# The scalings of a fused convolution and attention kernel: moved from VectorE to ScalarE, with the softmax sums going the other way

## The chip, the cores and the metric

The kernel runs on all 8 NeuronCores of one Trainium2 chip. Each core gets the same program and all 32 images, in an order that puts its own four images last. The metric is the device time in microseconds of the slowest core, as the median of several executions.

Engine names in what follows: PE is TensorE, DVE is VectorE, ACT is ScalarE, POOL is GpSimd, SP is SyncE.

## What is computed

The input is 32 images of 128 channels by 48 x 48. Two blocks with residuals follow each other, each behind a group normalisation over the whole image (32 groups of 4 channels):

```python
x = x + conv(gn(x), ...)        # 1x1 conv 128->32, a 3x3 depthwise conv whose taps are made from the image, 1x1 conv 32->128
x = x + attention(gn(x), ...)   # Nystrom attention, 8 heads of 16, 64 landmarks, 6 pseudo-inverse steps, a 33-tap residual conv
...
col = abs_x.sum(axis=-1)
row = abs_x.sum(axis=-2)
z = jnp.swapaxes(x, -1, -2) / (jnp.max(col) * jnp.max(row))   # a maximum over ALL images and heads
```

The starting value of the pseudo-inverse divides by maxima over all 32 images. So every core runs the convolution block, and the landmark softmax behind it, for all 32 images, and only then attention for its own four.

## The kernel before

The program has three phases one after another: `phase_conv` (the convolution rounds, 0 to about 372 us of the profiled execution), `phase_pinv` (to about 440 us) and `phase_attention` (to the end). The change touches `phase_conv` alone.

`phase_conv` is a software pipeline. Each engine runs `one(t)` for t = -3 to 30 in an order written out by hand, and a `last_rounds` of its own for t = 31; engines meet only through semaphores. An engine takes its instructions strictly in the order of its list, so one that waits holds up all that stand behind it. Round t works on several images at once: t + 3 is loaded, squared on ACT (`image_square`) and its maxima taken on DVE; t + 2 gets its mean and its normalisation; t + 1 goes through the first 1x1 conv and the 3x3 conv; t goes through the last 1x1 conv and the residual, which gives image t of x1; t - 1 has x1 summed and squared; t - 2 has x1 normalised at the landmarks; t - 3 goes through the landmark scores and their softmax.

One group normalisation serves two images per round: PE multiplies the sums of image t + 2 (of x) and of t - 2 (of x1) by a group matrix (`group_stats`, L829), DVE turns them into means and variances (`statistics`, L402), POOL raises the variance plus epsilon to -0.5 (`rstd`, L286, into `r2`), and `r2` then scales two things: the 32 columns of 1x1 weights of image t + 2 (`wcs`) and the 64 landmark sums of image t - 2 (`xl`). Before, both are done by DVE in `scale` (L433), the second with the mean taken off in the same instruction. `wcs` is used by PE in `select` (L843) and in `f_chunk` (L797), `xl` in `landmarks` (L857).

The list of each engine for one full round, in words:

- POOL (`one`, L364): `spread_keys` of image t - 3, which spreads the landmark keys `qk` over the heads (`kbd`, L298) and waits for ACT's copy of them; `x1_half_1`, a first pairwise sum of x1 of image t - 1 (L278); `rstd` (L289); then waits for DVE's two scalings (`n_xs`, `l_xl`, L377 and L379); `x1_half_2` (L284); `image_half`, the pairwise sum of image t + 3 (`hx`, L271); `normalise`, the softmax of image t - 3 (L304), which waits for DVE's reciprocal.
- ACT (`one`, L754): `image_mean` of t + 2 (from `hx`, L623), `x1_mean_` of t - 2 (L635), three `f_out` of t + 1 (L645, out of PSUM), `x1_square` of t - 1 (L630), `softmax_exp` of t - 3 (four exponentials with an accumulated sum each, L671), `y_out` (L653), `image_square` of t + 3 (L618), `y_out`, `dynamic_weights` (L658), `landmarks_out` of t - 2 (the copy into `qk`, L663).
- DVE (`one`, L573): two `residual` (L399), `statistics` with `centre`, one of three `maxima` (L431), `scale`, `score_max` (L469), two more `residual`, `landmark_sums` (L459), `tap_factors` (L445), `softmax_factor` (L471), the other two `maxima`.

`spread_keys(t - 3)` of round t needs the `qk` that ACT writes at the end of its round t - 1, since `landmarks_out` there works on the same image.

## Time and profile before

| | |
|---|---|
| median of three executions | 706.33 us (706.16, 706.33, 723.34) |
| the profiled execution | 705.82 us |
| its span on the slowest core (core 4) | 704.0 us; the 8 cores lie between 699.2 and 704.0 |
| mean granted clock of TensorE, core 4 | 0.991 |
| busy share of the span | PE 89%, DVE 76%, ACT 76%, POOL 52% |

The time of the profiled execution is its span plus 1.8 us around it. A row of a timeline gives the start of an instruction in us from the span's start, its length, its engine, line and operation, what it writes and reads, and in brackets how long the engine had stood idle before it and which instruction ended that idleness. Rows of ACT and DVE overlap a little: the next instruction starts before the record of the one ahead ends, so what one instruction costs its engine is read from start to start. An ACT instruction that also accumulates a sum along its row is followed by a small one that reads the sum out (ACTIVATION_READ_ACCUMULATOR).

### The profile page before, as it was taken

The numbers are of one execution on the slowest core, as the hardware profiler recorded it, in microseconds if no ns is written. First come the engines' busy times: TensorE is split into PE (matmuls) and PEld (weight loads), VectorE is DVE, ScalarE is ACT, GpSimd is POOL, SyncE is SP. The second block draws the span as 40 slices with busy tenths as digits, with TensorE's granted clock in tenths as the row PEclk, the third lists the DMA queues.
The fourth block names the chain that finished last, engine by engine and source line by source line (L and its number), as shares of the span: only waits on it lengthen the run. The fifth ranks groups of instructions, "written<-read, shape, count | busy, mean of one in ns | idle before, by whom it ended". The sixth has DMA issues, their size and how long they took to land. (4 is left out here: it accounts for less than half of the span.)

```text
span 704.0 us, 18279 instructions; the slowest of 8 cores (699.2 to 704.0 us)
## 1 busy us (share of the span) xinstructions
PE 624.2 (89%) x7020; PEld 356.9 (51%) x7052; DVE 535.4 (76%) x1141; ACT 532.0 (76%) x1189; POOL 364.1 (52%) x341
## 2 busy tenths in 40 slices
PE   0899899889999999999697998799989998999896
PEld 0444444444444444445456888554554455445532
DVE  2598888888889888886566999568656865685568
ACT  3589999999999999998574987756575657565643
POOL 2389888988889888896632542032203220322002
PEclk9999999999999999999899999999999999999999
DMA  8433323362233322300000000000010001001001
GB/s 254 154 137 135 130 86 125 137 193 95 111 137 135 134 92 114 136 1 2 1 1 0 1 2 1 3 1 2 17 54 1 1 27 45 2 1 42 28 3 68
DMA packets 8086, 45.96 MB, mean 65 GB/s; under 512 B 704, under 2 KB 3008, under 8 KB 3520
## 3 DMA queue, kind: packets, MB, share of 16 engines
q1 hardware_dynamic: 8000, 44.79, 18.1%
q8 instruction: 57, 0.93, 0.6%
q14 instruction: 29, 0.24, 0.1%
HBM read 40.07 MB, written 4.72 MB: 64 GB/s over the span
## 5 line engine op out<-in xcount | busy, mean ns | idle before, releaser
L825 PE MATMUL PS<-c_FP,c_Wd 128*64 128x288 f32 x768 | 108.1, 416 | 0.7 <-ACT c_FP L645 0.7
L399 DVE SCALAR_TENSOR_TENSOR X<-PS,c_bias_o,XV 128x576 f32<-128x576 f32 x128 | 98.2, 802 | 2.1 <-PE PS L794 2.1
L271 POOL TENSOR_TENSOR c_hx<-XV 128x1152 f32<-128x1152 f32 x32 | 86.4, 2700 | 2.3 <-DVE c_wcs L438 2.0
L431 DVE TENSOR_REDUCE c_raw<-XV 128x3 f32<-128x768 f32 x96 | 86.9, 930 | 0.0
L1505 DVE TENSOR_REDUCE M<-PS 128x8 bf16<-128x512 f32 x72 | 46.4, 686 | 47.6 <-remote 44.8
L812 PE MATMUL PS<-XV,c_wcs 128*32 128x384 f32 (+1 forms) x768 | 78.3, 498 | 1.1 <-ACT c_FP L645 0.2
L278 POOL TENSOR_TENSOR c_sum<-X 128x1152 f32<-128x1152 f32 x31 | 71.0, 2290 | 4.9 <-issue 4.6
L618 ACT ACTIVATE junk<-XV 128x2304 bf16<-128x2304 f32 x32 | 68.8, 2151 | 3.2 <-DMA XV<-in_x 1.9
L825 PEld LDWEIGHTS PS<-c_FP,c_Wd 128*64 128x64 f32 x768 | 52.0, 137 | 35.3 <-ACT c_FP L645 3.4
L645 ACT ACTIVATE c_FP<-PS,c_fb 128x384 f32<-128x384 f32 x96 | 53.8, 607 | 17.4 <-PE PS L812 17.3
L1457 POOL TENSOR_TENSOR X<-X,Z 128x384 f32<-128x384 f32 x23 | 23.0, 1001 | 82.9 <-ACT Z L1670 82.9
L630 ACT ACTIVATE junk<-X 128x2304 bf16<-128x2304 f32 x31 | 65.5, 2114 | 0.0
L1540 DVE RECIPROCAL rec<-PS 128x384 f32<-128x384 f32 x23 | 58.7, 2554 | 8.7 <-PE PS L1835 8.7
L1630 ACT ACTIVATE E<-PS 128x768 f32<-128x768 f32 x48 | 38.9, 823 | 34.2 <-PE PS L1809 34.2
L794 PE MATMUL PS<-c_Y,c_T 32*128 32x288 f32 x512 | 55.5, 447 | 0.0
L284 POOL TENSOR_TENSOR c_sum<-c_sum 128x576 f32<-128x576 f32 x31 | 40.7, 1312 | 25.5 <-DVE c_xl L443 24.8
L1622 ACT ACTIVATE E<-PS 128x1024 f32<-128x1024 f32 x36 | 36.9, 1025 | 14.9 <-PE PS L1743 14.8
L1330 POOL COPY VH<-XV 32x408 f32<-32x408 f32 (+1 forms) x24 | 11.9, 495 | 64.8 <-ACT XV L1652 63.3
L1111 POOL TENSOR_SCALAR V<-Q 128x512 f32<-128x512 f32 x24 | 20.1, 837 | 44.7 <-DVE Q L1172 22.7
L623 ACT ACTIVATE c_junkm<-c_hx 128x1152 bf16<-128x1152 f32 x32 | 38.8, 1212 | 0.7 <-POOL c_hx L271 0.7
L671 ACT ACTIVATE c_ex<-PS,c_nmx 128x64 f32<-128x64 f32 x120 | 35.9, 313 | 1.3 <-DVE c_nmx L469 1.1
L794 PEld LDWEIGHTS PS<-c_Y,c_T 32*128 32x128 f32 x512 | 26.4, 183 | 19.3 <-issue 19.2
(232 smaller groups left out, 1489.4 us busy)
## 6 DMA issues: line engine op xcount, KB each, us to landing
XV<-in_x SPq DMA_DIRECT2D x32, 1152.0 KB, 5.9
out<-X SPq DMA_DIRECT2D x3, 1152.0 KB, 4.3
out<-X SPq DMA_DIRECT2D x1, 768.0 KB, 3.2
c_T<-in_tables SPq DMA_DIRECT2D x1, 609.5 KB, 10.5
TM<-in_skew SPq DMA_DIRECT2D x1, 512.0 KB, 8.8
TNP<-in_skew SPq DMA_DIRECT2D x1, 384.0 KB, 11.0
out<-X SPq DMA_DIRECT2D x2, 192.0 KB, 1.9
K<-in_consts SPq DMA_DIRECT2D x1, 377.0 KB, 8.1
```

What stands on the lines that cost most here:

```text
L271: p.tensor_tensor(hx[:], X[:, u % XRING, 0:N // 2], X[:, u % XRING, N // 2:N], ALU.add).then_inc(x_half, 1)
L278: p.tensor_tensor(sum1[:], seg[:, :, 0:SEG // 2], seg[:, :, SEG // 2:SEG], ALU.add)
L399: v.scalar_tensor_tensor(out_rows(X1[:, b % MINE, :], half, par), PS[:, O_BANK + par:O_BANK + par + 3:2, 0:YCOLS].rearrange("p h (i w) -> ...
L431: v.tensor_reduce(raw2[:, n % 2, KK * k:KK * (k + 1)], part, axis=AX.XY, op=ALU.max)
L618: a.activation(junk[:, int(u == 1)], src, ACT.Square, scale=N ** -0.5, accum_out=st[:, u % 2, 2:3])
L630: a.activation(sink, src, ACT.Square, scale=N ** -0.5, accum_out=st[:, b % 2, 3:4]).then_inc(x1_squared, 1)
L645: a.activation(FP[:, per * c:per * (c + 1), 1:WW + 1], PS[:, f_bank(c), F_COLS[c]].rearrange("p (i w) -> p i w", w=WW), ACT.Relu, bias=fb[ ...
L794: last = mm(PS[:, O_BANK + q, 0:YCOLS], wfz[rows, q, :], Y[rows, b % 2, YCOLS * half:YCOLS * (half + 1)], start=True, stop=True)
L812: last = mm(dst[:, WW * (first - per * c):WW * (last_ - per * c)], wcs[:, m % 2, :], rows[:, r0:r0 + 2 * (last_ - first) - 1:2, :], start= ...
L825: last = mm(PS[64 * h:64 * (h + 1), Y_BANK + half, Y_COLS], Wd[:, m % 2, 64 * dx:64 * (dx + 1)], FP[:, i0:i0 + 2 * per - 1:2, dx:dx + WW], ...
L1505: v.tensor_reduce(bass.AP(groups.tensor, groups.offset, [list(groups.ap[0]), [ROWS, PAIRS], [1, 2]]), PS[:, AUX[bank], :].rearrange("p (g ...
L1540: v.reciprocal(rec[:], PS[:, DEN_BANK, 0:CW]).then_inc(den_free, 1)
```

## The change

In the convolution rounds:

- ACT gets a new `factors(t)` between the three `f_out` and `x1_square`: it waits for `rstd` of its own round (`st_rstd`), multiplies the weights by `r2` into `wcs`, waits for `lcen` (`l_cen`) and multiplies it by `r2` into `xl`.
- DVE's `scale` goes. `statistics` instead writes the landmark sums less their mean into a new tile `lcen`, which needs no `r2`. What is left is `own_factors`, a wait for `st_rstd` and two small copies for the core's own images (t = 30 and 31 alone), and, in the last round, a `last_scale` that does what `scale` did. `gseg` is written in the last round alone.
- POOL's waits for `n_xs` and `l_xl` ahead of `x1_half_2` go.
- The exponentials no longer accumulate; DVE's `softmax_factor` adds them up with a reduction (128 x 256 to 128 x 4) and a drain ahead of the reciprocal. The pair of images of the last round keeps its accumulated sums.
- PE's `select` gets a wait for `n_centred`, which DVE gives once `XS` is written.

```diff
--- before.py
+++ after.py
@@ -162,7 +162,7 @@
 
         st = t_("st", [C, 2, 4])
         gm2, g2, v2, r2, mhalf = (t_(n, [C, 2]) for n in ("gm2", "g2", "v2", "r2", "mhalf"))
-        gseg = t_("gseg", [C, 1])
+        gseg, lcen = t_("gseg", [C, 1]), t_("lcen", [C, LM])
         raw2 = t_("raw2", [C, 2, TAPS])
         XS, nfb = t_("XS", [C, SLOTS_F, TR]), t_("nfb", [C, 1])
         T3 = t_("T3", [TR, 128])
@@ -373,10 +373,6 @@
                     x1_half_1(t - 1)
                 if here(t + 2) or here(t - 2):
                     rstd(t)
-                if here(t + 2):
-                    wait(n_xs, t + 3)
-                if here(t - 2):
-                    wait(l_xl, t - 1)
                 if here(t - 1) and t - 1 < B - 1:
                     x1_half_2(t - 1)
                 if here(t + 3):
@@ -403,13 +399,16 @@
 
                 dve.wait_ge(st_ps, turn(t))
                 v.tensor_copy(gm2[:], pS[:, 0:2])
-                v.tensor_scalar(gseg[:], pS[:, 1:2], float(SEG), None, ALU.mult)
+                if t == B - 1:
+                    v.tensor_scalar(gseg[:], pS[:, 1:2], float(SEG), None, ALU.mult)
                 if here(t + 2):
                     v.tensor_scalar(nfb[:], pS[:, 0:1], -1.0, None, ALU.mult)
                 v.drain()
                 v.scalar_tensor_tensor(g2[:], pS[:, 0:2], 1.0, gm2[:], ALU.mult, ALU.mult)
                 v.drain()
                 v.scalar_tensor_tensor(v2[:], pS[:, 2:4], EPS, g2[:], ALU.add, ALU.subtract).then_inc(st_var, 1)
+                if here(t - 2) and t < B - 1:
+                    v.scalar_tensor_tensor(lcen[:], pS[:, 1:2].to_broadcast([C, LM]), -float(SEG), lsum[:, t % 2, :], ALU.mult, ALU.add).then_inc(l_cen, 1)
                 if here(t + 2):
                     centre(t + 2)
 
@@ -420,7 +419,7 @@
                 v.tensor_tensor(spread, raw2[:, n % 2, :].rearrange("p (y x) -> p y x", y=KK).unsqueeze(1).to_broadcast([C, 2, KK, KK]),
                                 mean.unsqueeze(3).to_broadcast([C, 2, KK, KK]), ALU.subtract)
                 v.tensor_tensor(XS[:, :, 2 * KK:4 * KK], st[:, n % 2, 0:1].unsqueeze(2).to_broadcast([C, SLOTS_F, 2 * KK]),
-                                mean.to_broadcast([C, SLOTS_F, 2 * KK]), ALU.subtract)
+                                mean.to_broadcast([C, SLOTS_F, 2 * KK]), ALU.subtract).then_inc(n_centred, 1)
 
             def maxima(n, k):
 
@@ -430,17 +429,18 @@
                 part = X[:, n % XRING, side * WW * k:side * WW * (k + 1)].rearrange("p (r l c) -> p l r c", r=side, l=KK)
                 v.tensor_reduce(raw2[:, n % 2, KK * k:KK * (k + 1)], part, axis=AX.XY, op=ALU.max)
 
-            def scale(t):
-
-                n, l = t + 2, t - 2
-                dve.wait_ge(st_rstd, turn(t))
-                if here(n):
-                    v.tensor_scalar(wcs[:, n % 2, :], wc4[:, 0:CM], r2[:, 0:1], None, ALU.mult).then_inc(n_xs, 1)
-                if here(l):
-                    if l >= FIRST:
-                        v.tensor_copy(R2[:, l - FIRST:l - FIRST + 1], r2[:, 1:2]).then_inc(d_factors, 1)
-                        v.tensor_scalar(NM2[:, l - FIRST:l - FIRST + 1], gm2[:, 1:2], -1.0, r2[:, 1:2], ALU.mult, ALU.mult).then_inc(d_factors, 1)
-                    v.tensor_scalar(xl[:], lsum[:, l % 2, :], gseg[:], r2[:, 1:2], ALU.subtract, ALU.mult).then_inc(l_xl, 1)
+            def own_factors(t):
+
+                l = t - 2
+                if FIRST <= l:
+                    dve.wait_ge(st_rstd, turn(t))
+                    v.tensor_copy(R2[:, l - FIRST:l - FIRST + 1], r2[:, 1:2]).then_inc(d_factors, 1)
+                    v.tensor_scalar(NM2[:, l - FIRST:l - FIRST + 1], gm2[:, 1:2], -1.0, r2[:, 1:2], ALU.mult, ALU.mult).then_inc(d_factors, 1)
+
+            def last_scale(t):
+
+                own_factors(t)
+                v.tensor_scalar(xl[:], lsum[:, t % 2, :], gseg[:], r2[:, 1:2], ALU.subtract, ALU.mult).then_inc(l_xl, 1)
 
             def tap_factors(n):
 
@@ -471,6 +471,8 @@
             def softmax_factor(y):
 
                 dve.wait_ge(l_exp, y + 1)
+                v.tensor_reduce(SM[:, y, :], ex[:], axis=AX.X, op=ALU.add)
+                v.drain()
                 v.reciprocal(RC[:, y, :], SM[:, y, :]).then_inc(l_rc, 1)
 
             def column_max(j):
@@ -548,7 +550,7 @@
                 landmark_sums(t - 1)
                 values_out(1)
                 score_max(t - 3)
-                scale(t)
+                last_scale(t)
                 statistics_pair()
                 scale_pair()
                 values_out(2)
@@ -587,7 +589,7 @@
                 if here(t + 3):
                     maxima(t + 3, 0)
                 if chain:
-                    scale(t)
+                    own_factors(t)
                 if here(t - 3):
                     score_max(t - 3)
                 if here(t):
@@ -617,6 +619,15 @@
                 src = X[:, u % XRING, :]
                 a.activation(junk[:, int(u == 1)], src, ACT.Square, scale=N ** -0.5, accum_out=st[:, u % 2, 2:3])
 
+            def factors(t):
+
+                act.wait_ge(st_rstd, turn(t))
+                if here(t + 2):
+                    a.activation(wcs[:, t % 2, :], wc4[:, 0:CM], ACT.Copy, scale=r2[:, 0:1]).then_inc(n_xs, 1)
+                if here(t - 2):
+                    act.wait_ge(l_cen, t - 1)
+                    a.activation(xl[:], lcen[:], ACT.Copy, scale=r2[:, 1:2]).then_inc(l_xl, 1)
+
             def image_mean(u):
 
                 act.wait_ge(x_half, u + 1)
@@ -668,8 +679,7 @@
                 if y >= 1:
                     act.wait_ge(l_xs, y)
                 for p in range(PAIRS):
-                    last = a.activation(ex[:, p, :], pL[:, 256 + LM * p:256 + LM * (p + 1)], ACT.Exp, bias=nmx[:, p:p + 1],
-                                        accum_out=SM[:, y, p:p + 1])
+                    last = a.activation(ex[:, p, :], pL[:, 256 + LM * p:256 + LM * (p + 1)], ACT.Exp, bias=nmx[:, p:p + 1])
                 last.then_inc(l_exp, 1)
 
             def norm(c):
@@ -764,6 +774,8 @@
                 if here(t + 1):
                     for c in range(FCH):
                         f_out(t + 1, c)
+                if here(t + 2) or here(t - 2):
+                    factors(t)
                 if here(t - 1) and t < B:
                     x1_square(t - 1)
                 if here(t - 3):
@@ -843,6 +855,7 @@
             def select(n):
 
                 pe.wait_ge(n_xs, n + 1)
+                pe.wait_ge(n_centred, n + 1)
                 for q in range(SLOTS_F):
                     mm(pS[0:TR, 128 + CM * q:128 + CM * (q + 1)], XS[:, q, :], wcs[:, n % 2, :], start=True, stop=True)
                 for rows in quarters:
```

On ACT, one full round from the copy of the keys on (`c_qk` the keys, `c_junkm` and `c_junkl` throw-away outputs of the means, `c_FP` the feature maps, `c_ex` the exponentials, `c_r` is `r2`). Before:

```order
L663 COPY c_qk<-PS 128x128 [waits l_land]
L623 ACTIVATE c_junkm,c_st<-c_hx 128x1152 [waits x_half]
L635 ACTIVATE c_junkl,c_st<-c_lsum 128x64 [waits x1_sums]
L645 ACTIVATE c_FP<-PS,c_fb 128x8x48 [waits conv_ready,n_t,f_ready]
L645 ACTIVATE c_FP<-PS,c_fb 128x8x48 [waits f_ready] x2
L630 ACTIVATE junk,c_st<-X 128x2304 [waits resid]
L671 ACTIVATE c_ex,SM<-PS,c_nmx 128x64 [waits l_xs,l_max]
```

and now:

```order
L674 COPY c_qk<-PS 128x128 [waits l_land]
L634 ACTIVATE c_junkm,c_st<-c_hx 128x1152 [waits x_half]
L646 ACTIVATE c_junkl,c_st<-c_lsum 128x64 [waits x1_sums]
L656 ACTIVATE c_FP<-PS,c_fb 128x8x48 [waits conv_ready,n_t,f_ready]
L656 ACTIVATE c_FP<-PS,c_fb 128x8x48 [waits f_ready] x2
L626 ACTIVATE c_wcs<-c_T,c_r 128x32 [waits st_rstd]
L629 ACTIVATE c_xl<-c_lcen,c_r 128x64 [waits st_land]
L641 ACTIVATE junk,c_st<-X 128x2304 [waits resid]
L682 ACTIVATE c_ex<-PS,c_nmx 128x64 [waits l_xs,l_max]
```

Two instructions stand new between the last feature map and the square of x1, the first of them waiting for POOL's reciprocal root (`st_rstd`), the second for DVE's centred sums; the exponentials no longer write `SM`.

On POOL, one full round (`c_kbd` spread keys, `c_sum` the pairwise sums of x1, `c_r` the reciprocal root, `c_hx` the pairwise sum of the image, `XALL` the softmax). Before:

```order
L298 TENSOR_TENSOR c_kbd<-c_qk,c_pmask 128x512 [waits l_qk]
L278 TENSOR_TENSOR c_sum<-X 128x1152 [waits resid]
L289 TENSOR_TENSOR c_r<-c_v,c_mhalf 128x2 [waits st_var]
L284 TENSOR_TENSOR c_sum<-c_sum 128x576 [waits n_xs,l_xl,x1_sums]
L271 TENSOR_TENSOR c_hx<-XV 128x1152 [waits x_loaded3,x_mean]
L304 TENSOR_TENSOR XALL<-c_ex,RC 128x256 [waits l_rc]
```

and now:

```order
L298 TENSOR_TENSOR c_kbd<-c_qk,c_pmask 128x512 [waits l_qk]
L278 TENSOR_TENSOR c_sum<-X 128x1152 [waits resid]
L289 TENSOR_TENSOR c_r<-c_v,c_mhalf 128x2 [waits st_var]
L284 TENSOR_TENSOR c_sum<-c_sum 128x576 [waits x1_sums]
L271 TENSOR_TENSOR c_hx<-XV 128x1152 [waits x_loaded3,x_mean]
L304 TENSOR_TENSOR XALL<-c_ex,RC 128x256 [waits l_rc]
```

The order is the same; the second pairwise sum waits for `x1_sums` alone. The first row's wait for `l_qk`, which ACT's copy of the keys gives, is unchanged.

On DVE, one full round from the group means to the tap factors (`c_gm` means, `c_v` variances, `c_XS` the centred rows for the taps, `c_raw` maxima, `c_nmx` the score maxima, `X` the residual's output). Before:

```order
L405 COPY c_gm<-PS 128x2 [waits st_ps]
L406 TENSOR_SCALAR c_gseg<-PS 128x1
L408 TENSOR_SCALAR c_nfb<-PS 128x1
L410 SCALAR_TENSOR_TENSOR c_g<-PS,c_gm 128x2
L412 SCALAR_TENSOR_TENSOR c_v<-PS,c_g 128x2
L420 TENSOR_TENSOR c_XS<-c_raw,PS 128x2x3x3
L422 TENSOR_TENSOR c_XS<-c_st,PS 128x4x6
L431 TENSOR_REDUCE c_raw<-XV 128x3 [waits x_loaded2]
L438 TENSOR_SCALAR c_wcs<-c_T,c_r 128x32 [waits st_rstd]
L443 TENSOR_SCALAR c_xl<-c_lsum,c_gseg,c_r 128x64
L469 TENSOR_REDUCE c_nmx<-PS 128x4 [waits l_sim]
```

and now:

```order
L401 COPY c_gm<-PS 128x2 [waits st_ps]
L405 TENSOR_SCALAR c_nfb<-PS 128x1
L407 SCALAR_TENSOR_TENSOR c_g<-PS,c_gm 128x2
L409 SCALAR_TENSOR_TENSOR c_v<-PS,c_g 128x2
L411 SCALAR_TENSOR_TENSOR c_lcen<-PS,c_lsum 128x64
L419 TENSOR_TENSOR c_XS<-c_raw,PS 128x2x3x3
L421 TENSOR_TENSOR c_XS<-c_st,PS 128x4x6
L430 TENSOR_REDUCE c_raw<-XV 128x3 [waits x_loaded3]
L469 TENSOR_REDUCE c_nmx<-PS 128x4 [waits l_sim]
```

The two scalings and the wait for `st_rstd` are gone, `gseg` too, and one instruction that writes `c_lcen` stands right behind the variances.

## Rows read from the trace of the kernel before

**Rows 1.** Busy time by engine (count), granted clock, DMA share, GB/s, in two stretches

```profile
200.00:260.00 60.00, 55.71 (x630) 28.16 (x626) 53.40 (x144) 56.99 (x143) 51.68 (x37) 1.00 0.34 120
338.00:344.00 6.00, 3.80 (x24) 3.13 (x24) 4.12 (x17) 2.49 (x14) 0.98 (x2) 0.72 0.00 0
```

**Rows 2.** Group by line on ACT, 40 to 300 us: busy, mean; idle before, releaser

```profile
L645 ACT ACTIVATE c_FP<-PS,c_fb 128x384 f32<-128x384 f32 x81 | 45.2, 609 | 13.5 <-PE PS L812 13.5
```

**Rows 3.** Groups by line on POOL, the same stretch

```profile
L284 POOL TENSOR_TENSOR c_sum<-c_sum 128x576 f32<-128x576 f32 x27 | 35.4, 1313 | 22.8 <-DVE c_xl L443 22.2 <-DVE c_wcs L438 0.6
L298 POOL TENSOR_TENSOR c_kbd<-c_qk,c_pmask 128x512 f32<-128x512 f32 x25 | 26.2, 1047 | 3.7 <-ACT c_qk L663 3.6
```

**Rows 4.** Timeline of ACT, one round (start, length, work, idle before)

```profile
228.23 2.11 ACT L630 ACTIVATE junk<-X 128x2304 bf16<-128x2304 f32 x1
...
230.34 0.30 ACT L671 ACTIVATE c_ex<-PS,c_nmx 128x64 f32<-128x64 f32 x1
230.54 0.20 ACT L671 ACTIVATION_READ_ACCUMULATOR c_ex<-PS,c_nmx 128x1 f32 x1
230.63 0.31 ACT L671 ACTIVATE c_ex<-PS,c_nmx 128x64 f32<-128x64 f32 x1
...
234.40 0.31 ACT L663 COPY c_qk<-PS 128x128 f32<-128x128 f32 x1
234.54 1.23 ACT L623 ACTIVATE c_junkm<-c_hx 128x1152 bf16<-128x1152 f32 x1
...
237.54 0.58 ACT L645 ACTIVATE c_FP<-PS,c_fb 128x384 f32<-128x384 f32 x1 [0.50 <-PE PS L812]
238.02 2.11 ACT L630 ACTIVATE junk<-X 128x2304 bf16<-128x2304 f32 x1
```

**Rows 5.** Timeline of POOL, the same round

```profile
231.35 2.70 POOL L271 TENSOR_TENSOR c_hx<-XV 128x1152 f32<-128x1152 f32 x1
234.02 0.60 POOL L304 TENSOR_TENSOR XALL<-c_ex,RC 128x256 f32<-128x256 f32 x1
234.88 1.04 POOL L298 TENSOR_TENSOR c_kbd<-c_qk,c_pmask 128x512 f32<-128x512 f32 x1 [0.26 <-ACT c_qk L663]
236.08 2.28 POOL L278 TENSOR_TENSOR c_sum<-X 128x1152 f32<-128x1152 f32 x1 [0.16 <-issue]
238.33 0.70 POOL L289 TENSOR_TENSOR c_r<-c_v,c_mhalf 128x2 f32<-128x2 f32 x1
239.87 1.31 POOL L284 TENSOR_TENSOR c_sum<-c_sum 128x576 f32<-128x576 f32 x1 [0.84 <-DVE c_xl L443]
```

**Rows 6.** Timeline of DVE, the same round: first weight scaling, score maxima

```profile
239.06 0.24 DVE L438 TENSOR_SCALAR c_wcs<-c_T,c_r 128x32 f32<-128x32 f32 x1 [0.60 <-POOL c_r L289]
...
239.43 0.42 DVE L469 TENSOR_REDUCE c_nmx<-PS 128x4 f32<-128x256 f32 x1
```

**Rows 7.** Timeline of POOL, start of the program and rounds 1 and 2

```profile
10.04 2.67 POOL L271 TENSOR_TENSOR c_hx<-XV 128x1152 f32<-128x1152 f32 x1 [0.28 <-issue]
...
42.13 0.70 POOL L289 TENSOR_TENSOR c_r<-c_v,c_mhalf 128x2 f32<-128x2 f32 x1 [0.85 <-DVE c_v L412]
...
50.73 0.70 POOL L289 TENSOR_TENSOR c_r<-c_v,c_mhalf 128x2 f32<-128x2 f32 x1 [0.47 <-DVE c_v L412]
```

**Rows 8.** Timeline of ACT, the same stretches

```profile
12.74 1.16 ACT L623 ACTIVATE c_junkm<-c_hx 128x1152 bf16<-128x1152 f32 x1 [0.68 <-POOL c_hx L271]
...
42.72 2.11 ACT L630 ACTIVATE junk<-X 128x2304 bf16<-128x2304 f32 x1
...
51.15 2.11 ACT L630 ACTIVATE junk<-X 128x2304 bf16<-128x2304 f32 x1
```

**Rows 9.** Timeline of PE behind the last round

```profile
333.73 0.91 PE L906 MATMUL PS<-XV,W 128*128 128x384 f32 x2
...
339.76 0.25 PE L952 MATMUL PS<-c_st,K 128*32 128x8 f32 x8 [3.79 <-ACT c_junkl L635]
340.45 1.62 PE L906 MATMUL PS<-XV,W 128*128 128x384 f32 x2 [0.44 <-ACT XV L679]
```

More of the change, by code:

```diff
@@ L180, in phase_conv @@
         x_half, x_mean, x1_half, x1_sums, x1_mean, x1_squared = (s(n) for n in ("x_half", "x_mean", "x1_half", "x1_sums", "x1_mean", "x1_squared"))
-        st_ps, st_var, st_rstd = (s("st_" + n) for n in ("ps", "var", "rstd"))
+        st_ps, st_var, st_rstd, n_centred, l_cen = (s("st_" + n) for n in ("ps", "var", "rstd", "centred", "land"))
         n_xs, n_sel, n_t, n_wps, n_w = (s("n_" + n) for n in ("xs", "sel", "t", "wps", "w"))
```

## Prediction

> **What bounds the kernel now.** I read the busy time by stretch first. In the middle of the rounds ACT is busy for 57.0 of 60 us, PE for 55.7, DVE for 53.4, POOL for 51.7, at a granted clock of 1.00 [rows 1]. With four engines that full, the round is set by how they hand work to each other, so I went on to what each one waits for. ACT waits for one thing of weight: the third feature map, 13.5 us in 27 rounds, 0.50 each [rows 2]. POOL waits for DVE's scalings, 22.8 us in 27 rounds, some 0.84 each, and a little for ACT's copy of the keys [rows 3]. The change goes for the first of these two waits of POOL.
>
> The timelines then show who paces whom. From one square of x1 to the next ACT takes 238.02 - 228.23 = 9.79 us [rows 4], and only the 0.50 in it is idle. POOL starts spreading the keys at 234.88, and what ends its wait there is ACT's copy of the keys, which began at 234.40 [rows 4, 5]. So ACT runs through, and POOL is tied to ACT twice: it starts each round behind the copy of the keys, and waits 0.84 later on. POOL's own work would fit into 9.79 - 0.25 - (0.84 - 0.16) = 8.86 us (0.16 is the gap that the first pairwise sum shows too, and that stays) [rows 5]. POOL is thus not the engine whose wait makes the round long; without the wait for the scalings it would wait longer for the next keys.
>
> **The change part by part.**
>
> *POOL's wait goes.* This gains about 0.7 us on POOL in each round and nothing on the round: the pairwise sum of the next image is ready earlier for an ACT that shows no wait for it, and `normalise` ends earlier ahead of the same wait for `qk`. I cost it at 0. The cover is ACT's own list of 9.3 busy us; if that were shorter than POOL's 8.86, the gain would show.
>
> *ACT waits for the reciprocal root.* This is the term that decides. The root of a round ends on POOL at 238.33 + 0.70 = 239.03 [rows 5], while ACT before begins its square at 238.02 [rows 4]. ACT now has to stand still for 1.01 us, plus the hand-over from POOL, 0.03 where ACT waited for POOL at the start (10.04 + 2.67 = 12.71, start 12.74 [rows 7, 8]). And the root can't come earlier: ahead of it on POOL stand the spreading of the keys and the first pairwise sum, and these start at ACT's copy of the keys. A loop closes that wasn't there: ACT's factors, square, exponentials, two copies and the other square, the copy of the keys; then POOL's spreading, sum and root; then ACT's factors again. Behind the waiting instruction stand the square of x1, the exponentials, both `y_out` (PE's `out_half` waits for them), the loaded image's square, the dynamic weights and the copy of the keys, for which POOL waits.
>
> The loop, in one round: from the square to the copy of the keys 234.40 - 228.23 = 6.17 on ACT [rows 4]; from that copy to the end of the root 239.03 - 234.40 = 4.63 through POOL [rows 4, 5]; 0.03 for the hand-over; and the next two terms.
>
> *Two activations more on ACT.* No row shows a copy with a scale from a tile of 32 or 64 columns. Nearest is the exponential, also 64 columns with a tile operand: 0.20 from its start to that of the instruction behind it [rows 4]. From below, the copy of the keys, 128 columns without one, takes 0.14 start to start; from above, the whole record of an exponential, 0.30. I take 0.20 for `xl` and 0.17 for the smaller `wcs`, 0.37 in all, between 0.28 and 0.61.
>
> The Trainium skill's page "ScalarE: Activation LUTs", section "Rules for kernel authors", budgets about 0.3 us for each activation and 0.83 ns for each element of a row. That is an estimate of 0.68 us for the two, and by it the sum below would come out some 9 us higher, at 745. For the exponential it gives 0.35, and the row has 0.30 for the record but only 0.20 until the next starts [rows 4], so I keep the row.
>
> *Four sums less on ACT.* An exponential and its read-out together take 230.63 - 230.34 = 0.29, the read-out 0.09 of it [rows 4]. Four read-outs less are 0.36. The saving is 0 if what holds up the next exponential is the engine and not the read-out, and 4 x (0.29 - 0.14) = 0.60 if an exponential then goes as quickly as the copy of the keys. I take 0.36.
>
> *DVE.* It loses two scalings (0.37 start to start), `gseg`, and its wait of 0.60 for the root [rows 6]. It gets the reduction of the exponentials, as large as the score maxima at 0.42 [rows 6], a drain, and the centring, which I bound by the same 0.42 (from below by nothing). Loss and gain about cancel, and the wait that goes covers the rest: 0. What could be late next is the chain exponentials, sum, reciprocal, `normalise`, spreading. Before, 234.40 - 230.34 = 4.06 us lie between the first exponential and the copy of the keys; the chain needs 0.9 for the exponentials, up to 0.9 for sum, drain and reciprocal and 0.6 for `normalise` [rows 4 to 6]. Over a microsecond is left, so it costs nothing as long as DVE isn't over a microsecond behind.
>
> *PE* waits for `wcs` and for the centred rows. The rows are written before the root begins, and `wcs` comes 0.2 us after the root as before: 0.
>
> *The sum.* A round from round 3 on: 6.17 - 0.36 + 4.63 + 0.03 + 0.37 = 10.84, so 1.05 us more than 9.79. Rounds 3 to 30 are 28: 29.4. Ahead of them no keys are spread, and the root follows the variances [rows 7]: round 1 gets 42.83 + 0.03 + 0.17 - 42.72 = 0.31 and round 2 gets 51.43 + 0.03 + 0.37 - 51.15 = 0.68 [rows 7, 8]; still earlier ACT waits for PE anyway. Behind the rounds DVE has two reductions more while PE and POOL wait for the last softmax; one of them I put on the path, 0.5. Altogether 0.31 + 0.68 + 29.4 + 0.5 = 30.9 us. On the 705.8 of the profiled execution that is 736.7 us. The median of the runs shown, 706.3, lies within 0.1% of that execution, so no correction is made.
>
> The ends: with 0.28 for the activations and 0.60 saved, 0.72 a round, 0.9 + 28 x 0.72 = 21 and 727 us; with 0.61 and nothing saved, 1.65 a round, 1.4 + 28 x 1.65 + 0.5 = 48 and 754 us.
>
> **The rivals.**
>
> *POOL gets ahead and ACT never waits* (not slower). The place is the root on POOL. Each round POOL is freed from 0.7 us; if that moved the root forward against ACT, the root would be done by the time of the third feature map, and the round would stay ACT's own: 9.79 + 0.37 - 0.36 = 9.80, so 706 us, or 9.79 + 0.28 - 0.60 = 9.47 and 706 - 28 x 0.32 = 697 us. For it: the wait taken away is the longest on POOL [rows 3]. Against it: `spread_keys` heads POOL's round and its keys come from the end of ACT's round before, so POOL can't get ahead of ACT by more than the 0.25 it already waits there [rows 5]. It would decide from the point where the root ends less than some 0.3 us behind the third feature map. I give it 9%, and 3% more to a gain of over 2%, which would need the 0.50 in front of the feature map [rows 2] to go too: 9.79 - 0.32 - 0.50 = 8.97, 683 us.
>
> The Trainium skill's page "Perfetto Trace Analysis", section "Identifying the Most-Contended Engine", has the engine with the highest occupancy as the one to work on. By it ACT is the bound, its list stays as long as it was (0.37 against 0.36), and the time would be the 706 of this rival. The rows agree that ACT is fullest [rows 1], but they also show that the root ends 1 us behind the place at which ACT now asks for it.
>
> *TensorE's clock falls* (slower still). With rounds of 10.84 PE stands idle longer. Behind the last round, after an idle 3.79 us, a pair of matmuls took 1.62 instead of 0.91 and the granted clock of that stretch was 0.72, a mean between the two levels, 1.2 and 2.4 GHz [rows 1, 9]. Were all of PE's 55.7 x 9.79 / 60 = 9.1 us of a round to take 1.78 times as long, a round would be 16.2 us and the time about 885. Against it: the idleness added is 1.05 us a round, spread over several waits, and the rounds shown have 1.00. 2%.
>
> **Chances.** The forecast with its ends, 727 to 754, has 86%; the rivals 9%, 3% and 2%. The range, 724 to 752, holds the forecast but for the last of its upper end, and leaves out the rivals. A measurement of this kernel can tell a difference of about 2%, here 14 us or 0.5 us a round, from none: slower by more than that 88%, within it 9%, faster 3%.
>
> **What would show it.** If right: ACT's first wait in a round is then at the scaling of the weights, some 1 us, for POOL's root, and its wait for the third feature map is unchanged; POOL waits nothing ahead of `x1_half_2` and about 1.5 to 2 us ahead of `spread_keys`, for ACT's copy of the keys; DVE no longer waits for the root; squares of x1 follow each other at 10.8 us. If the exponentials start 0.20 apart, the fourth term is right; the distance from the scaling of the weights to the square gives the third. The forecast is wrong if ACT finds the root ready when it gets there, if POOL starts spreading the keys well behind the copy of the keys (then `normalise` is late), or if PE's granted clock in the rounds is below 1.

## The result and the profile after

The changed kernel takes 737.51 us, the median of four runs (735.96 to 739.62). Two of the four runs of the kernel before that stand beside them were disturbed, so the ratio is taken from the others: 1.0445, 95% interval 1.0413 to 1.0477. The change costs 31 us; the forecast was 736.7. The profiled execution took 739.62 us; its slowest core, core 2, has a span of 737.6 us, the others 729.9 to 734.4.

The busy times in the stretch of [rows 1], kernel after:

```profile
200.00:260.00 60.00, 50.59 (x558) 24.20 (x560) 48.36 (x123) 51.35 (x115) 48.00 (x35) 1.00 0.28 100
```

ACT fell from 56.99 to 51.35, PE from 55.71 to 50.59, at a granted clock of 1.00 as before. No engine is as full as ACT was, and yet the rounds are longer: that points to a loop between engines rather than to one that is overloaded. The groups of ACT and POOL from 40 to 300 us, after, answer to [rows 2, 3]:

```profile
L656 ACT ACTIVATE c_FP<-PS,c_fb 128x384 f32<-128x384 f32 x74 | 41.1, 606 | 12.1 <-PE PS L824 12.1
L626 ACT ACTIVATE c_wcs<-c_T,c_r 128x32 f32<-128x32 f32 x24 | 7.7, 322 | 21.2 <-POOL c_r L289 21.2
```

```profile
L284 POOL TENSOR_TENSOR c_sum<-c_sum 128x576 f32<-128x576 f32 x24 | 31.5, 1311 | 3.8 <-issue 3.8
L298 POOL TENSOR_TENSOR c_kbd<-c_qk,c_pmask 128x512 f32<-128x512 f32 x23 | 24.0, 1042 | 35.6 <-DVE X L395 34.3 <-ACT c_qk L674 1.4
```

POOL's wait for the scalings is gone (22.8 us before; the 3.8 are its issue gap of 0.16), ACT has a new wait of 21.2 us in 24 rounds for the root, and POOL waits 35.6 us ahead of spreading the keys. One round of ACT and of POOL, after (timelines, columns as in [rows 4, 5]):

```profile
236.72 2.11 ACT L641 ACTIVATE junk<-X 128x2304 bf16<-128x2304 f32 x1
...
238.83 0.90 ACT L682 ACTIVATE c_ex<-PS,c_nmx 128x64 f32<-128x64 f32 x4
239.61 0.41 ACT L664 COPY c_Y<-PS 128x288 f32<-128x288 f32 x1
...
242.51 0.30 ACT L674 COPY c_qk<-PS 128x128 f32<-128x128 f32 x1
...
245.65 0.58 ACT L656 ACTIVATE c_FP<-PS,c_fb 128x384 f32<-128x384 f32 x1 [0.51 <-PE PS L824]
247.16 0.32 ACT L626 ACTIVATE c_wcs<-c_T,c_r 128x32 f32<-128x32 f32 x1 [0.93 <-POOL c_r L289]
247.39 0.33 ACT L629 ACTIVATE c_xl<-c_lcen,c_r 128x64 f32<-128x64 f32 x1
247.63 2.11 ACT L641 ACTIVATE junk<-X 128x2304 bf16<-128x2304 f32 x1
```

```profile
240.61 0.61 POOL L304 TENSOR_TENSOR XALL<-c_ex,RC 128x256 f32<-128x256 f32 x1 [0.26 <-DVE RC L476]
242.98 1.04 POOL L298 TENSOR_TENSOR c_kbd<-c_qk,c_pmask 128x512 f32<-128x512 f32 x1 [1.76 <-DVE X L395]
244.19 2.28 POOL L278 TENSOR_TENSOR c_sum<-X 128x1152 f32<-128x1152 f32 x1 [0.16 <-issue]
246.41 0.71 POOL L289 TENSOR_TENSOR c_r<-c_v,c_mhalf 128x2 f32<-128x2 f32 x1
```

The loop can be followed through both: ACT's copy of the keys starts at 242.51, POOL's spreading at 242.98, its sum, and its root ends at 247.12; ACT's scaling starts at 247.16, and the next square at 247.63, 10.91 us after the one before. The profile puts POOL's wait at L298 down to a residual of DVE, an instruction that the code there doesn't wait for (it waits for `l_qk` alone) and that ended close to the copy: the first of the two residuals at 242.05 below is over at about 242.8, the copy at 242.81. Which of the two it is, the first experiment decides. DVE in the same round, after:

```profile
239.76 0.42 DVE L474 TENSOR_REDUCE SM<-c_ex 128x4 f32<-128x256 f32 x1 [0.25 <-ACT c_ex L682]
...
242.05 1.53 DVE L395 SCALAR_TENSOR_TENSOR X<-PS,c_bias_o,XV 128x576 f32<-128x576 f32 x2
244.75 0.16 DVE L401 COPY c_gm<-PS 128x2 f32<-128x2 f32 x1 [1.17 <-PE PS L852]
...
245.38 0.22 DVE L411 SCALAR_TENSOR_TENSOR c_lcen<-PS,c_lsum 128x64 f32<-128x64 f32 x1
245.51 0.17 DVE L419 TENSOR_TENSOR c_XS<-c_raw,PS 128x18 f32<-128x18 f32 x1
```

It has time to spare: it no longer waits for the root [rows 6], but 1.17 us for the group means.

### The profile page after: what moved, and what is told of

Read it like the earlier page. It is cut to its first block and busy times, and to the rows that moved or that the text cites. A ratio compares the mean times of both kernels' runs of the same rounds, so it can differ in the third digit from the quotient of the medians.

```text
span 737.6 us, 18219 instructions; the slowest of 8 cores (729.9 to 737.6 us)
## 1 busy us (share of the span) xinstructions
PE 638.0 (86%) x7052; PEld 355.9 (48%) x7052; DVE 542.3 (74%) x1106; ACT 536.6 (73%) x1130; POOL 364.8 (49%) x341
## 5 line engine op out<-in xcount | busy, mean ns | idle before, releaser
L824 PE MATMUL PS<-XV,c_wcs 128*32 128x384 f32 (+1 forms) x768 | 82.4, 501 | 4.6 <-ACT c_Y L664 3.6
L1553 DVE RECIPROCAL rec<-PS 128x384 f32<-128x384 f32 x23 | 58.8, 2555 | 7.4 <-PE PS L1848 7.4
L806 PE MATMUL PS<-c_Y,c_T 32*128 32x288 f32 x512 | 58.1, 447 | 0.0
L298 POOL TENSOR_TENSOR c_kbd<-c_qk,c_pmask 128x512 f32<-128x512 f32 x30 | 31.3, 1042 | 43.5 <-DVE X L395 41.3
L806 PEld LDWEIGHTS PS<-c_Y,c_T 32*128 32x128 f32 x512 | 28.9, 183 | 19.3 <-issue 19.2
```

The lines of the kernel that those rows point to most:

```text
L806: last = mm(PS[:, O_BANK + q, 0:YCOLS], wfz[rows, q, :], Y[rows, b % 2, YCOLS * half:YCOLS * (half + 1)], start=True, stop=True)
L824: last = mm(dst[:, WW * (first - per * c):WW * (last_ - per * c)], wcs[:, m % 2, :], rows[:, r0:r0 + 2 * (last_ - first) - 1:2, :], start= ...
L1553: v.reciprocal(rec[:], PS[:, DEN_BANK, 0:CW]).then_inc(den_free, 1)
```

## The experiments

All ratios are to the kernel before, timed beside the edited kernel on the same chip. E1 to E4 edit the changed kernel, E5 to E11 the kernel before.

**E1: the keys copied earlier.** On ACT, `landmarks_out` moves ahead of the second `y_out` and the dynamic weights.

```diff
+                if here(t - 2):
+                    landmarks_out(t - 2)
                 if here(t + 1):
                     y_out(t + 1, 1)
                 if here(t + 2):
                     dynamic_weights(t + 2)
-                if here(t - 2):
-                    landmarks_out(t - 2)
```

> The changed kernel with one move on ScalarE: the copy of the landmark keys goes ahead of the second y_out and the dynamic weights, which take 0.50 us of the list. Theory (the loop ACT factors to copy of the keys, POOL spreading, sum and root, ACT factors): what starts POOL's spreading is the copy of the keys, so the loop and the round get 0.50 us shorter, 10.4 instead of 10.9, and 28 rounds give 14 us: about 723 us. Rival (POOL's spreading is released by DVE's residual, as the groups by line of the changed kernel say): POOL starts no earlier, the round stays 10.9 and the time 737 us.

Measured: 723.69 us, ratio 1.0257 (1.0234 to 1.0280). POOL's timeline, E1:

```profile
233.42 1.04 POOL L298 TENSOR_TENSOR c_kbd<-c_qk,c_pmask 128x512 f32<-128x512 f32 x1 [1.07 <-ACT c_qk L674]
```

and the scaling behind it on ACT:

```profile
237.59 0.32 ACT L626 ACTIVATE c_wcs<-c_T,c_r 128x32 f32<-128x32 f32 x1 [0.41 <-POOL c_r L289]
```

With the copy 0.5 us earlier the profile names it as what ends POOL's wait, the round is 10.39 us, 0.52 shorter, and ACT's wait falls to 0.41. So POOL waits for the copy of the keys, and the loop runs through it.

**E2: the sum ahead of the keys.** On POOL, `x1_half_1` moves ahead of `spread_keys`.

```diff
+                if here(t - 1) and t - 1 < B - 1:
+                    x1_half_1(t - 1)
                 if here(t - 3):
                     spread_keys(t - 3)
-                if here(t - 1) and t - 1 < B - 1:
-                    x1_half_1(t - 1)
                 if here(t + 2) or here(t - 2):
                     rstd(t)
```

> The changed kernel with one move on POOL: the first pairwise sum of x1 goes ahead of the spreading of the keys, into the time in which POOL waits for them. Theory (the loop): the root then follows the variances, about 3.1 us behind the copy of the keys instead of 3.9; ACT finds it nearly ready, waits 0.1 to 0.3 us instead of 0.94, and the round is 10.0 to 10.2 us, 28 x 0.8 = 22 us less: about 715 us. Rival (the round is longer because of the work itself: two activations on ACT, a longer list on DVE): nothing but the order on POOL changes, so 737 us.

Measured: 715.50 us, ratio 1.0143 (1.0119 to 1.0166). The same loop, cut at POOL's end. E2's POOL and ACT, one round:

```profile
230.00 1.05 POOL L298 TENSOR_TENSOR c_kbd<-c_qk,c_pmask 128x512 f32<-128x512 f32 x1
231.57 0.70 POOL L289 TENSOR_TENSOR c_r<-c_v,c_mhalf 128x2 f32<-128x2 f32 x1 [0.52 <-DVE c_v L409]
```

```profile
232.31 0.32 ACT L626 ACTIVATE c_wcs<-c_T,c_r 128x32 f32<-128x32 f32 x1 [0.15 <-POOL c_r L289]
```

The root now follows DVE's variances, and ACT's wait is 0.15.

**E3: the scalings behind the square.** On ACT, `factors(t)` stands behind `x1_square` instead of ahead of it.

```diff
-                if here(t + 2) or here(t - 2):
-                    factors(t)
                 if here(t - 1) and t < B:
                     x1_square(t - 1)
+                if here(t + 2) or here(t - 2):
+                    factors(t)
```

> The changed kernel with the two scalings on ScalarE behind the square of x1 instead of ahead of it. Theory (the loop): the square of 2.1 us covers the wait for the root, ACT does not wait, and the round is ACT's own list again, 9.79 + 0.46 for the two activations - 0.38 for the exponentials = 9.87 us, so 2 us more than the kernel before: about 708 us. Rival (the work itself): the same work as in the changed kernel, 737 us. Rival (the scaled weights come 1.4 us later, and PE's select, the tap factors and the dynamic weights become late): between the two, 715 to 730 us, with a wait of ACT at the dynamic weights.

Measured: 707.88 us, ratio 1.0030 (1.0015 to 1.0045). E3's ACT, one round:

```profile
228.62 2.11 ACT L641 ACTIVATE junk<-X 128x2304 bf16<-128x2304 f32 x1
230.63 0.19 ACT L641 ACTIVATION_READ_ACCUMULATOR junk<-X 128x1 f32 x1
230.72 0.31 ACT L626 ACTIVATE c_wcs<-c_T,c_r 128x32 f32<-128x32 f32 x1
230.93 0.33 ACT L629 ACTIVATE c_xl<-c_lcen,c_r 128x64 f32<-128x64 f32 x1
231.17 0.91 ACT L682 ACTIVATE c_ex<-PS,c_nmx 128x64 f32<-128x64 f32 x4
```

The same two instructions, 2.1 us later in ACT's list, find the root ready. 29 of the 31 us are back by this one move: it is the place in the list that costs, not the work.

**E4: the sums back on ACT.** The exponentials accumulate again, and DVE's reduction and its drain go.

```diff
-                v.tensor_reduce(SM[:, y, :], ex[:], axis=AX.X, op=ALU.add)
-                v.drain()
...
-                    last = a.activation(ex[:, p, :], ..., ACT.Exp, bias=nmx[:, p:p + 1])
+                    last = a.activation(ex[:, p, :], ..., ACT.Exp, bias=nmx[:, p:p + 1], accum_out=SM[:, y, p:p + 1])
```

> The changed kernel with the exponentials' sums back on ScalarE's accumulator and without the reduction on VectorE. Theory (the loop): the exponentials stand inside the loop, so the 0.38 us that they were shortened by come back in every round: 11.3 us a round, 28 x 0.38 = 11 us more: 748 us. Rival (the exponentials are off the path, the wait for the root takes up any gain): 737 us, with a wait at the root that is 0.38 shorter.

Measured: 747.14 us, ratio 1.0593 (1.0568 to 1.0618). The four read-outs lie on the loop: 1.0593 - 1.0445 = 0.0148 of 706 us is 10.4 us, over 28 rounds 0.37 each; they were put at 0.36.

**E5: POOL's wait taken out of the kernel before.**

```diff
-                if here(t + 2):
-                    wait(n_xs, t + 3)
-                if here(t - 2):
-                    wait(l_xl, t - 1)
```

> The kernel before with one part of the change alone: POOL does not wait for the scalings ahead of the second pairwise sum. Theory (ACT paces the rounds of the kernel before with its list of 9.29 us and the 0.50 in front of the third feature map): POOL only waits longer for the keys, the round stays 9.79 and the time 706 us (704 to 708). Rival (POOL's wait of 0.84 us in each round is on the path, as its size suggests): 0.7 us less in 28 rounds, 686 us.

Measured: 732.99 us, ratio 1.0375 (1.0362 to 1.0389). Neither theory had it. E5's DVE and POOL, one round:

```profile
234.33 0.24 DVE L434 TENSOR_SCALAR c_wcs<-c_T,c_r 128x32 f32<-128x32 f32 x1 [0.40 <-POOL c_r L289]
234.48 1.34 DVE L439 TENSOR_SCALAR c_xl<-c_lsum,c_gseg,c_r 128x64 f32<-128x64 f32 x1
235.74 0.41 DVE L465 TENSOR_REDUCE c_nmx<-PS 128x4 f32<-128x256 f32 x1
```

```profile
233.59 0.70 POOL L289 TENSOR_TENSOR c_r<-c_v,c_mhalf 128x2 f32<-128x2 f32 x1
234.45 1.31 POOL L284 TENSOR_TENSOR c_sum<-c_sum 128x576 f32<-128x576 f32 x1 [0.16 <-issue]
```

The scaling of the landmarks takes 1.34 us instead of 0.31, and it ends (235.82) with POOL's sum (235.76), which began 0.03 ahead of it. So the wait was not idle: it kept POOL's long instruction from starting while DVE scales. The score maxima behind `xl` come a microsecond later, and ACT waits for them ahead of its exponentials:

```profile
236.19 0.32 ACT L667 ACTIVATE c_ex<-PS,c_nmx 128x64 f32<-128x64 f32 x1 [0.70 <-DVE c_nmx L465]
```

The rounds are 10.60. This is a loop as well: from ACT's copy of the keys over POOL's root and DVE's scalings and score maxima back to ACT's exponentials. In the kernel before it had a little to spare: the maxima ended at 239.43 + 0.42 = 239.85 [rows 6], and ACT came to its exponentials at 238.02 + 2.11 = 240.13 [rows 4]. Less a hand-over of 0.04 (236.15 to 236.19 here), 0.24 of the 1.03 that the scaling grew by were covered; the other 0.79 are close to the 0.81 that a round grew by.

The long scaling fits the page "SBUF — State Buffer" of the Trainium skill, section "Who interferes with whom": GpSimd shares a pair of ports with VectorE, scalings can use it if their operands allow it while reductions can't, and the one that comes second blocks until the other instruction is over. If that is what happens here, a scaling that reads PSUM instead of SBUF may be free of POOL; E9 tests that.

**E6: the sums alone.** The kernel before, with the exponentials' sums on DVE (E4's edit the other way round) and nothing else.

> The kernel before with one part of the change alone: the sums of the exponentials on VectorE. Theory (ACT paces): ACT's list gets 0.38 us shorter, 9.41, and POOL with its wait comes to 8.86 + 0.68 = 9.54 us, so POOL's own list with the wait is next: 28 x 0.25 = 7 us less, 699 us (696 to 702). Rival (the reduction makes VectorE or the softmax late): 706 us or more, with waits for the reciprocal.

Measured: 703.47 us, ratio 0.9966 (0.9954 to 0.9978), short of the range. The later rounds (12 to 29) are 9.57 us on average, 9.54 expected, but the first ones gain nothing. POOL's timeline in an early round, E6:

```profile
102.31 1.33 POOL L284 TENSOR_TENSOR c_sum<-c_sum 128x576 f32<-128x576 f32 x1 [0.84 <-DVE c_xl L443]
103.60 2.71 POOL L271 TENSOR_TENSOR c_hx<-XV 128x1152 f32<-128x1152 f32 x1
106.23 0.64 POOL L304 TENSOR_TENSOR XALL<-c_ex,RC 128x256 f32<-128x256 f32 x1
106.78 0.56 POOL L387 MEMSET BD<- 128x512 f32 x1
107.27 1.07 POOL L298 TENSOR_TENSOR c_kbd<-c_qk,c_pmask 128x512 f32<-128x512 f32 x1
```

In rounds 0 to 10 POOL also clears a tile for the later phases (0.5 to 0.8 us). Here POOL has no wait for the keys: it is the bound, with 9.97 us from root to root (100.77 to 110.74) and the 0.84 in it. The kernel before is the same there (roots from 60.25 to 140.69 in eight rounds, 10.06 each).

**E7 and E8: both edits, and with E2's as well.** E7 is E5 and E6 in one; E8 has the sum ahead of the keys too.

> The kernel before with the sums of the exponentials on VectorE and without POOL's wait for the scalings. Theory: POOL's 8.86 us no longer binds, ACT's 9.41 does, 28 x 0.38 = 11 us less: 695 us (693 to 698). VectorE's list without waits is 8.93 + 0.49 = 9.42 us, so it fills up too; if its wait for the root (0.6 us) stays, the round is 9.5 to 10.0 and the time 698 to 712 us: that is the rival.

> As the kernel before with the sums on VectorE and no wait of POOL for the scalings, and with POOL's first pairwise sum ahead of the spreading of the keys. Theory: the root ends about 3.9 us behind the copy of the keys instead of 4.6, VectorE finds it ready behind its first maxima, and nothing but lists of 9.4 us on ACT and VectorE is left: 695 us (692 to 698), not slower than without the move. Rival (the spreading of the keys, 0.6 us later, makes PE's scores and the convolution behind them late): 700 us or more.

Measured: 736.35 us, ratio 1.0435 (1.0418 to 1.0452), and 736.99 us, ratio 1.0411 (1.0386 to 1.0437). Both miss by some 40 us, and both show what E5 shows: `xl` has a median of 1.33 us in either. Their expectations were written before E5's result was known. E7 is 3 us slower than E5, in the rounds in which POOL clears tiles (rounds 4 to 11 take 88.8 us, mean of the eight cores; E5: 85.0); why was not followed up.

**E9: E5, with `xl` scaled out of PSUM.** DVE centres the landmark sums into a free piece of the statistics' PSUM tile, ahead of the root, and scales them from there in all rounds but the last; PE's `select` waits for it.

```diff
+                elif here(t - 2):
+                    v.scalar_tensor_tensor(pS[:, 16:16 + LM], pS[:, 1:2].to_broadcast([C, LM]), -float(SEG), lsum[:, t % 2, :], ALU.mult, ALU.add)
...
-                    v.tensor_scalar(xl[:], lsum[:, l % 2, :], gseg[:], r2[:, 1:2], ALU.subtract, ALU.mult).then_inc(l_xl, 1)
+                        v.tensor_scalar(xl[:], pS[:, 16:16 + LM], r2[:, 1:2], None, ALU.mult).then_inc(l_xl, 1)
```

> As e5 (the kernel before without POOL's wait for the scalings), but VectorE writes the centred landmark sums to PSUM, in statistics, and scales them from there, so the scaling no longer reads its 64 columns from SBUF. Theory, formed on e5, where that scaling took 1.33 instead of 0.31 us and ended with POOL's second pairwise sum: the scaling and POOL's sum got in each other's way at SBUF, and POOL's wait in the kernel before kept them apart. Then the scaling takes 0.2 to 0.3 us again beside POOL's sum, ACT paces the rounds, 9.79, also those in which POOL clears tiles (10.0 before, eight of them): 703 us (701 to 706). Rival (POOL that runs ahead costs time in another way, or VectorE's scaling is held up by something else): 725 to 735 us as in e5.

Measured: 708.59 us, ratio 1.0035 (1.0012 to 1.0059). The instructions of that line, E9 (shortest, median, longest in ns):

```profile
L445 DVE TENSOR_SCALAR c_xl<-PS,c_r x29: 274/279/282, 54.8 to 328.1; 128x64 f32<-128x64 f32 x29
```

One of them, and the sum of POOL that starts 0.03 ahead of it as in E5:

```profile
240.43 0.28 DVE L445 TENSOR_SCALAR c_xl<-PS,c_r 128x64 f32<-128x64 f32 x1
```

```profile
240.40 1.32 POOL L284 TENSOR_TENSOR c_sum<-c_sum 128x576 f32<-128x576 f32 x1 [0.16 <-issue]
```

Beside the same sum of POOL, the scaling is never over 0.28 us. And POOL, E9, waits somewhere else:

```profile
236.09 1.04 POOL L298 TENSOR_TENSOR c_kbd<-c_qk,c_pmask 128x512 f32<-128x512 f32 x1 [0.88 <-ACT c_qk L665]
```

The wait of 0.84 is gone, POOL waits 0.88 for the keys, and the round is 9.78 us: taking POOL's wait away gains nothing on the later rounds, as the prediction had it. In rounds 4 to 11, in which POOL clears tiles, it does gain: 78.3 us instead of 80.4, means of the eight cores. The time is above the 701 to 706 expected because the first rounds lose more than that: the root of round 3 comes at 63.1 us, before at 58.8, means again. There `wcs`, still read from SBUF, meets POOL's pairwise sum of the image.

**E10: E9 with the sums on DVE.**

> As e9, with the sums of the exponentials on VectorE too. Theory: ACT's list with its one wait is 9.41 us, VectorE's 9.4, POOL's 8.9; the 27 distances between the roots of rounds 3 and 30 sum up to 265.9 us in the kernel before and would be 27 x 9.45 = 255 now, 11 us less: 695 us (693 to 699), faster than both kernels. Rival (VectorE, full, makes the tap factors and with them the dynamic weights late): 699 to 706 us.

Measured: 704.90 us, ratio 0.9994 (0.9977 to 1.0011), a miss. Most of the later rounds are 9.4 us, but the start shows what E9 only suggested; DVE and POOL, E10:

```profile
17.18 2.58 DVE L437 TENSOR_SCALAR c_wcs<-c_T,c_r 128x32 f32<-128x32 f32 x1
...
27.22 2.63 DVE L437 TENSOR_SCALAR c_wcs<-c_T,c_r 128x32 f32<-128x32 f32 x1
...
36.24 3.08 DVE L437 TENSOR_SCALAR c_wcs<-c_T,c_r 128x32 f32<-128x32 f32 x1
```

```profile
17.09 2.63 POOL L271 TENSOR_TENSOR c_hx<-XV 128x1152 f32<-128x1152 f32 x1
...
27.12 2.69 POOL L271 TENSOR_TENSOR c_hx<-XV 128x1152 f32<-128x1152 f32 x1
...
36.13 2.68 POOL L271 TENSOR_TENSOR c_hx<-XV 128x1152 f32<-128x1152 f32 x1
38.77 0.51 POOL L383 MEMSET XD<- 128x512 f32 x1
```

A scaling of 0.24 us takes as long as the POOL instruction that started 0.1 us ahead of it. It is the same as in E5, with another scaling and another length. The third, of 3.08 us, outlasts the sum of 2.68 and ends with the clearing that follows it on POOL (39.32 and 39.28).

**E11: E10 with the wait kept where it is needed.** POOL waits for `n_xs` in the first rounds only, and clears its tiles ahead of `normalise`, whose wait for the reciprocal then covers part of it.

```diff
+                if -2 <= t < 3:
+                    wait(n_xs, t + 3)
...
+                if 0 <= t < len(blocks):
+                    p.memset(blocks[t][:], 0.0)
                 if here(t - 3):
                     normalise(t - 3)
-                if 0 <= t < len(blocks):
-                    p.memset(blocks[t][:], 0.0)
```

> As e10, with two repairs for what its trace shows early. POOL waits for the scaled weights (n_xs) again in the first five rounds, since there VectorE's scaling of the weights took 2.58, 2.63 and 3.08 us beside POOL's sum of the image, as long as that sum, and the roots of round 1 came 3.1 us later than in the kernel before. And in the eleven rounds in which POOL clears tiles it does so ahead of normalise instead of behind it, in the time in which it waits for the reciprocal (0.51). Theory: 3.1 us less, and 9 rounds at 9.45 instead of 9.87, 3.8 less, from 704.9: 698 us (696 to 701), faster than both kernels by 1% and more. Rival (the early rounds are off the path, the clearing is not what makes rounds 4 to 12 longer): 703 to 706 us.

Measured: 698.81 us, ratio 0.9889 (0.9872 to 0.9905): 1.1% under the kernel before and 5% under the changed one. Its scalings of the weights, over the whole run, and its POOL in an early round:

```profile
L439 DVE TENSOR_SCALAR c_wcs<-c_T,c_r 128x32 f32<-128x32 f32 x32 | 8.7, 270 | 2.9 <-POOL c_r L289 2.0
```

```profile
107.72 1.32 POOL L284 TENSOR_TENSOR c_sum<-c_sum 128x576 f32<-128x576 f32 x1 [0.16 <-issue]
108.99 2.70 POOL L271 TENSOR_TENSOR c_hx<-XV 128x1152 f32<-128x1152 f32 x1
111.63 0.78 POOL L383 MEMSET VH<- 128x816 f32 x1
112.36 0.62 POOL L304 TENSOR_TENSOR XALL<-c_ex,RC 128x256 f32<-128x256 f32 x1
```

The scalings are back at 0.27, the early rounds are 9.5 us, clearing included. The root of round 3 comes at 59.1 us (E10: 62.8) and rounds 4 to 11 take 75.9 (79.4), means of the eight cores: the two repairs gave 3.8 and 3.5 us, where 3.1 and 3.8 were expected.

## Why the prediction came out, and which of its terms did not

*The deciding term held.* ACT's wait for the root, 1.01 and a hand-over of 0.03 in the forecast, is 0.93, and closes the loop that was named. E1, E2 and E3 cut it at three places, and each gave back what its place on the loop was worth, within 1 us. The rival in which ACT finds the root ready (706) is what E3 makes of the kernel by moving the scalings; in the change itself it didn't come. The most occupied engine was thus no guide here: ACT's list was nearly as long as before (0.47 more, 0.38 less). Read as the prediction reads it, the rule of the Trainium skill's page "Perfetto Trace Analysis", section "Identifying the Most-Contended Engine", would have given 706.

*The terms of a round.* From the square to the copy of the keys 242.51 - 236.72 = 5.79 (forecast 6.17 - 0.36 = 5.81); from there to the end of the root 4.61 (4.63); the hand-over 0.04 (0.03). The two activations were mis-sized: 247.63 - 247.16 = 0.47, forecast 0.37, within its bounds of 0.28 and 0.61. They take 0.23 and 0.24, for 32 and 64 columns, where 0.17 and 0.20 were put: both were too low, the smaller one more so. The budget of the page "ScalarE: Activation LUTs" of the Trainium skill, section "Rules for kernel authors", an estimate of 0.68 for the two, is nearer to the sum of their records (0.65) than to what they cost the engine. The exponentials start 0.195 apart, so the four read-outs less are worth 0.38, forecast 0.36. Round: 10.91, forecast 10.84. The four lengths fill the round, so DVE and PE add nothing to it, as they were costed.

*The count of rounds.* The forecast took 9.79 for each of 28 rounds. That is the middle of the run. From root to root the slowest cores of the two profiled executions show (core 4 before, core 2 after):

| rounds | before | after | difference | forecast |
|---|---|---|---|---|
| 1 and 2 | 34.30 to 50.73 | 33.73 to 50.88 | 0.72 | 0.99 |
| 3 | 50.73 to 60.25 | 50.88 to 60.97 | 0.57 | 1.05 |
| 4 to 11 | 60.25 to 140.69 | 60.97 to 148.27 | 6.86 | 8.40 |
| 12 to 29 | 140.69 to 316.68 | 148.27 to 344.59 | 20.33 | 18.90 |
| 30 | 316.68 to 326.10 | 344.59 to 354.24 | 0.23 | 1.05 |
| sum | | | 28.71 | 30.39 |

Rounds 4 to 11 were mis-sized: before, POOL's clearing makes them 10.06 long, so the loop adds only 0.86 to them; after, the clearing lies in POOL's wait. Round 3, the first with keys to spread, cost half of what was forecast. Ahead of the root of round 30 no image is squared any more, and ACT's list is shorter there. Against these, the later rounds cost 1.13 each.

*The total.* One core of each kernel isn't enough for it, as the cores differ by some 3 us at the start and behind the rounds. Over all eight, the last maximum of the phase comes at 360.91 to 364.27 us before, mean 362.53, and at 392.06 to 395.16 after, mean 393.20: 30.67 later, forecast 30.9. Of this the rounds of the table have 28.94 (30.39), the stretch behind them 1.47 (0.5), and the start 0.26 (nothing). The close fit of the total is therefore in part luck: the rounds were put 1.45 too high, and what lies around them 1.23 too low.

The pseudo-inverse, from that maximum to the first exponential of attention, adds nothing on most cores. Seven of the eight cores take 78.2 to 78.3 us before, five 77.9 to 78.0 after. The others are longer at a lower granted clock: core 2 after takes 82.7, with a mean clock of 0.93 from 394 to 470 us, cores 0 and 3 take 79.7 and 79.8 at 0.96, and core 7 before takes 81.1 at 0.98 (365 to 441 us). The change doesn't touch that phase; why the clock is lower on single cores is open.

*TensorE's clock* is 1.00 in the rounds; that rival didn't come.

*POOL's wait, costed at 0*, holds in the changed kernel, where POOL waits 1.5 us a round for the keys, and, by E9, for the later rounds of the kernel before. In rounds 4 to 11 of that kernel it was worth 0.26 a round (E9), since the clearing makes POOL's list the longest there. And the reason given for the 0 was incomplete. The wait also shielded DVE's scalings from POOL's sums; the change may drop it at no cost only because it takes these scalings off DVE in the same step. By itself, dropping it costs 27 us (E5). Nothing in the prediction saw that.

## What to carry to other kernels

When an instruction moves to another engine, ask what it waits for, who feeds that, and whether the feeder waits for something further down the same list: the same change costs 31 us with its two activations of 0.23 us in front of a square and 2 us with them behind it. A wait that looks idle may keep two engines apart, so take it away alone before counting on it. A round measured in the middle of a run isn't the round of its first third: look for work that only some rounds have. And before explaining a difference of a few microseconds, look at all the cores.

## What was not expected of the hardware

A VectorE scaling from SBUF to SBUF, 0.24 or 0.31 us while POOL waits, ended with the POOL instruction beside it that had started up to 0.1 us earlier: 1.34 us beside a sum of 1.31 (E5), 2.58 and 2.63 beside sums of 2.63 and 2.69 (E10). The same scaling out of PSUM stayed at 0.28 (E9). It also has one operand less than in E5, but E10's scaling of the weights has no more operands and was held up. Reductions out of SBUF were not: one of 768 columns took 0.94 beside POOL's first sum in E5, with a mean of 0.93 over the kernel before. The shared ports named at E5 fit all of this; that they are the cause is not shown otherwise. E9 moved the read alone, while the result still goes to SBUF, so moving the read is enough; moving the write alone was not tried.

One row doesn't fit as simply. E10's third scaling (3.08) ended with the clearing that POOL began when its sum was over, although a clearing reads nothing and DVE's next instruction started at 38.78, as the sum ended. The rows don't show why.
